# An attention norm's affine steps on GpSimd, its unit rows on ScalarE, and the skip term as first summand of y

### What is the reference?

```python
def _L0_attn_ref(hidden_states, ln_weight, ln_bias, k_weight, q_weight, bias):
    ...
    x = (x - mu) * jax.lax.rsqrt(var + LN_EPS) * ln_weight + ln_bias
    Q = _l2_normalize(x)
    K = _l2_normalize(k_weight)
    s = jnp.clip(jnp.einsum('nh,ih->ni', Q, K), -1.0 + 1e-06, 1.0 - 1e-06)
    B = jnp.power(1.0 - jnp.arccos(s) / jnp.pi, TAU)
    X = jnp.einsum('ni,ih->nh', B, q_weight)
    X = _l2_normalize(X) + bias
    ...
def _L1_attn_ref(x, W_in, conv_w, conv_b, A_log, D, W_x, W_dt, b_dt, W_out):
    ...
    def step(h, inp):
        dt_t, Bs_t, x_t = inp
        h = h * jnp.exp(-A_exp[None] * dt_t[..., None]) + Bs_t[:, None, :]
        return (h, jnp.sum(h, axis=-1) + D * x_t)
    ...
    y = ys.transpose(1, 0, 2) * jax.nn.silu(z)
    return y @ W_out
...
x = _layernorm(x + _L0_attn_ref(x, ...), axis=-1)
x = _layernorm(x + _L0_ffn_ref(x, ...), axis=-1)
x = _layernorm(x + _L1_attn_ref(x, ...), axis=-1)
x = _layernorm(x + _L1_ffn_ref(x, ...), axis=-1)
```

### Which lines change?

The three affine steps of the attention's norm (times weight, plus bias, and the bias added to the residual) go from VectorE, where each was two halves, to GpSimd, where each is one operation on 1,024 columns after the adds of scans 18, 20 and 26. The multiplication by the reciprocal norm (unit rows) goes from VectorE to ScalarE, two tiles per iteration. The norm starts one iteration earlier. The skip term `XA * dsk` is no longer added at the end: for the first state of each half, VectorE issues `XA * dsk + HS` in the place of the memset, which starts the sum in `YX`. The add of the second state then reads `YX` in place of the first state's tile.

```diff
-        D_AT, A_AT = 0, 8
+        D_AT, A_AT = 0, 7
+        POOL_W, POOL_B, POOL_X = 18, 20, 26
...
+        def per_row(ap):
+
+            return ap[:, :].unsqueeze(1).to_broadcast([P, NT, H])
...
                 pool.wait_ge(sems["clear_done"], raised("clear_done", c, k + 1))
-                if n_ == 1:
-                    first = HS[:, (k - 1) % N_H, :]
+                if n_ > 1:
+                    pool.wait_ge(sems["y_sum_done"], raised("y_sum_done", c, pool_adds(k, shared) - 1))
+                g.tensor_tensor(out=YX[:, d, :], in0=YX[:, d, :], in1=HS[:, k % N_H, :], op=ALU.add)\
+                    .then_inc(sems["y_sum_done"], 1)
+
+            def affine(a, n):
+
+                pool.wait_ge(sems["xh_done"], raised("xh_done", a, 1))
+                if n == 0:
+                    g.tensor_tensor(out=XL[:, :, :], in0=XL[:, :, :], in1=per_row(lnw_bc), op=ALU.mult)\
+                        .then_inc(sems["xw_done"], 1)
+                elif n == 1:
+                    pool.wait_ge(sems["xw_done"], raised("xw_done", a, 1))
+                    g.tensor_tensor(out=XL[:, :, :], in0=XL[:, :, :], in1=per_row(lnb_bc), op=ALU.add)\
+                        .then_inc(sems["xln_done"], 1)
                 else:
-                    pool.wait_ge(sems["y_sum_done"], raised("y_sum_done", c, pool_adds(k, shared) - 1))
-                    first = YX[:, d, :]
-                g.tensor_tensor(out=YX[:, d, :], in0=first, in1=HS[:, k % N_H, :], op=ALU.add)\
-                    .then_inc(sems["y_sum_done"], 1)
+                    g.tensor_tensor(out=X[:, :, :], in0=X[:, :, :], in1=per_row(bias_bc), op=ALU.add)\
+                        .then_inc(sems["xbias_done"], 1)
...
                     for k in range(LEAD, NK):
-                        add_state(c, k, b is None)
+                        if c is not None:
+                            add_state(c, k, b is None)
+                        if a is not None and k in (POOL_W, POOL_B, POOL_X):
+                            affine(a, (POOL_W, POOL_B, POOL_X).index(k))
...
+            def unit_rows(a, n):
+
+                act.wait_ge(sems["rn_done"], raised("rn_done", a, 1))
+                for t in range(2 * n, 2 * n + 2):
+                    ins = s.activation(XL[:, t, :], XL[:, t, :], ACT.Copy, scale=rn[:, t:t + 1])
+                if n == 3:
+                    ins.then_inc(sems["qn_done"], 1)
...
-                        if a is not None and j == A_AT + 16:
+                        if a is not None and j == A_AT + 17:
                             act.wait_ge(sems["xln_done"], raised("xln_done", a, 1))
                             s.activation(SQA, XL[:, :, :], ACT.Square).then_inc(sems["sqA_done"], 1)
-                        if a is not None and j == A_AT + 18:
+                        if a is not None and j == A_AT + 19:
...
+                        if a is not None and 0 <= j - A_AT - 20 < 4:
+                            unit_rows(a, j - A_AT - 20)
...
-            def skip(c, d, shared):
+            def gate_z(c, d, shared):
 
                 dve.wait_ge(sems["y_sum_done"], raised("y_sum_done", c, pool_adds(NS * d + NS - 1, shared)))
-                ins = v.scalar_tensor_tensor(out=YX[:, d, :], in0=XA[:, d, :], scalar=dsk[:, d:d + 1],
-                                             in1=YX[:, d, :], op0=ALU.mult, op1=ALU.add)
...
                 if k == NS + NS // 2:
-                    skip(c, 0, shared)
-                    gate_z(c, 0)
+                    gate_z(c, 0, shared)
...
-                v.memset(clear_of[:, :], 0.0).then_inc(sems["clear_done"], 1)
+                d = k // NS
+                if k % NS == 0:
+                    v.scalar_tensor_tensor(out=YX[:, d, :], in0=XA[:, d, :], scalar=dsk[:, d:d + 1],
+                                           in1=HS[:, k % N_H, :], op0=ALU.mult, op1=ALU.add)\
+                        .then_inc(sems["clear_done"], 1)
+                else:
+                    v.memset(clear_of[:, :], 0.0).then_inc(sems["clear_done"], 1)
...
-                elif n in (11, 12, 13, 14):
-                    dve.wait_ge(sems["xh_done"], raised("xh_done", a, 1))
-                    h, row = n % 2, lnw_bc if n < 13 else lnb_bc
...
-                elif n in (15, 16):
-                    x = X[:, TPC * (n - 15):TPC * (n - 14), :]
-                    v.tensor_tensor(out=x, in0=x, in1=bias_bc[:, :].unsqueeze(1).to_broadcast([P, TPC, H]),
-                                    op=ALU.add).then_inc(sems["xbias_done"], 1)
-                elif n == 17:
+                elif n == 18:
                     dve.wait_ge(sems["sqA_done"], raised("sqA_done", a, 1))
...
-                elif 19 <= n < 23:
-                    dve.wait_ge(sems["rn_done"], raised("rn_done", a, 1))
-                    for t in range(2 * n - 38, 2 * n - 36):
-                        ins = v.tensor_scalar(XL[:, t, :], XL[:, t, :], rn[:, t:t + 1], None, ALU.mult)
-                    if n == 22:
-                        ins.then_inc(sems["qn_done"], 1)
...
-                                skip(c, ND - 1, b is None)
-                                gate_z(c, ND - 1)
+                                gate_z(c, ND - 1, b is None)
```

More of the change, by code:

```diff
@@ L228, in build_layer_stack @@
             ("x1_done", 1), ("x2_done", 1), ("x3_done", 1), ("x4_done", 1),
-            ("xh_done", 1), ("xbias_done", 2), ("nmrA_done", 1), ("nmrC_done", 1), ("nmrD_done", 1), ("xw_done", 1), ("xln_done", 1), ("sqA_done", 1),
+            ("xh_done", 1), ("xbias_done", 1), ("nmrA_done", 1), ("nmrC_done", 1), ("nmrD_done", 1), ("xw_done", 1), ("xln_done", 1), ("sqA_done", 1),
             ("n2_done", 2), ("rn_done", 2), ("qn_done", 1), ("qT_ps_done", 2), ("qT_done", 2),
@@ L241, in build_layer_stack @@
             ("spread_done", NK), ("dA_done", NK), ("scan_done", NK), ("clear_done", NK), ("y_sum_done", ND * NY),
-            ("yx_done", ND), ("yz_done", ND), ("oC_ps_done", 2), ("x2_kept", 1), ("yC_done", 1),
+            ("yz_done", ND), ("oC_ps_done", 2), ("x2_kept", 1), ("yC_done", 1),
             ("x3T_ps_done", 2), ("x3T_done", 2), ("lgD_ps_done", 1), ("mD_done", 1), ("exD_done", 1),
@@ L519, in add_state @@
                 pool.wait_ge(sems["clear_done"], raised("clear_done", c, k + 1))
-                if n_ == 1:
-                    first = HS[:, (k - 1) % N_H, :]
-                else:
-                    pool.wait_ge(sems["y_sum_done"], raised("y_sum_done", c, pool_adds(k, shared) - 1))
-                    first = YX[:, d, :]
-                g.tensor_tensor(out=YX[:, d, :], in0=first, in1=HS[:, k % N_H, :], op=ALU.add)\
-                    .then_inc(sems["y_sum_done"], 1)
+                if n_ > 1:
[11 more added lines that the diff above has]
+                        .then_inc(sems["xln_done"], 1)
+                else:
+                    g.tensor_tensor(out=X[:, :, :], in0=X[:, :, :], in1=per_row(bias_bc), op=ALU.add)\
+                        .then_inc(sems["xbias_done"], 1)
             def part(what, b, c=None, a=None, d=()):
-                if what == "mix_and_scan" and c is not None:
+                if what == "mix_and_scan":
                     for k in range(LEAD, NK):
-                        add_state(c, k, b is None)
+                        if c is not None:
+                            add_state(c, k, b is None)
+                        if a is not None and k in (POOL_W, POOL_B, POOL_X):
+                            affine(a, (POOL_W, POOL_B, POOL_X).index(k))
                 elif what == "scan_ahead":
@@ L875, in setup_rest @@
                 v.tensor_copy(parts[2], b2_r[:, :]).then_inc(setup_v, 1)
-            def skip(c, d, shared):
+            def gate_z(c, d, shared):
                 dve.wait_ge(sems["y_sum_done"], raised("y_sum_done", c, pool_adds(NS * d + NS - 1, shared)))
-                ins = v.scalar_tensor_tensor(out=YX[:, d, :], in0=XA[:, d, :], scalar=dsk[:, d:d + 1],
-                                             in1=YX[:, d, :], op0=ALU.mult, op1=ALU.add)
                 if shared:
-                    ins.then_inc(setup_v, 1)
+                    dve.wait_ge(pe_sum_done, pe_adds(NS * d + NS - 1))
+                    v.tensor_tensor(out=YX[:, d, :], in0=YX[:, d, :], in1=flat(PS[:, 2 * d:2 * d + 2, :]),
+                                    op=ALU.add).then_inc(setup_v, 1)
                     dve.wait_ge(setup_v, 10 + d)
[L885 to L891, removed]
                 v.tensor_tensor(out=YX[:, d, :], in0=YX[:, d, :], in1=ZS[:, d, :], op=ALU.mult)\
@@ L1063, in part @@
                     dve.wait_ge(sems["rn_done"], raised("rn_done", b, 2))
-                    dve.wait_ge(sems["xbias_done"], raised("xbias_done", b, 2))
+                    dve.wait_ge(sems["xbias_done"], raised("xbias_done", b, 1))
                     for t in range(NT):
```

### What did one profiled run look like?

How to read it: one execution, slowest core, us unless ns; L and a number is a source line. 1 busy time by engine, 2 the same in 40 slices (tenths; PEclk the granted TensorE clock), 3 DMA queues, 4 the chain that set the end, 5 groups by cost and what they waited for, 6 DMA issues and landing times.

```text
span 1799.1 us, 16053 instructions
## 1 busy us (share of the span) xinstructions
PE 1341.2 (75%) x5036; PEld 690.5 (38%) x5036; DVE 1407.5 (78%) x2594; ACT 992.7 (55%) x1312; POOL 636.1 (35%) x410
## 2 busy tenths in 40 slices
PE   2489688767878788787878787798878788776533
PEld 1333432344235622373236422472236423551123
DVE  4536889988998799879998799868997899519911
ACT  4344656375637566565738565665638564355312
POOL 1000046323642265234632355224532365243311
PEclk9589769986998788997999689986999699887756
DMA  7000000000000100010000000010000000020001
GB/s 195 12 0 1 12 1 1 1 11 24 1 0 11 36 1 24 2 45 1 24 0 23 24 24 0 8 39 1 23 1 25 11 24 1 12 59 12 12 23 35
DMA packets 53334, 34.12 MB, mean 19 GB/s; under 512 B 7145, under 2 KB 50072, under 8 KB 53248
## 3 DMA queue, kind: packets, MB, share of 16 engines
q1 hardware_dynamic: 49152, 25.05, 5.0%
q0 software_dynamic: 4096, 8.05, 1.5%
HBM read 20.32 MB, written 13.11 MB: 19 GB/s over the span
## 4 chain that ended last, share of the span: by engine, by line
PE 28%; issue 25%; DVE 24%; ACT 18%; POOL 2%; DMA 1%; DVEq 0%; SPq 0%; POOLq 0%; ACTq 0%
PE PS L1209 7%; PE PS L1230 5%; DVE wide L905 4%; DVE bst L808 3%; DVE hidden L986 3%; PE PS L1367 2%; PE PS L1407 2%; PE PS L1239 2%; PE PS L1193 2%; PE PS L1399 2%; ACT wide L697 2%; ACT wide L698 2%; ACT wide L707 1%; ACT wide L705 1%; PE PS L1292 1%
## 5 line engine op out<-in xcount | busy, mean ns | idle before, releaser
L905 DVE TENSOR_TENSOR_SCAN wide<-wide,PS 128x1024 f32<-128x1024 f32 x256 | 584.6, 2284 | 12.3 <-ACT wide L618 9.5
L525 POOL TENSOR_TENSOR XS<-XS,wide 128x1024 f32<-128x1024 f32 x210 | 419.2, 1996 | 302.1 <-DVE clear_of L917 302.1
L1209 PE MATMUL PS<-XT,w1b_s 128*128 128x512 f32 x512 | 323.9, 719 | 0.0
L647 ACT ACTIVATE hidden<-PS,b_s 128x512 f32<-128x512 f32 x256 | 174.7, 683 | 245.3 <-DVE hidden L986 172.3
L618 ACT ACTIVATE wide<-DT,nega 128x1024 f32<-128x1024 f32 x256 | 289.7, 1138 | 27.8 <-DVE wide L905 26.9
L1230 PE MATMUL PS<-hidden,w2b_s 128*128 128x512 f32 x512 | 281.8, 637 | 11.1 <-DVE hidden L986 11.1
L986 DVE TENSOR_TENSOR hidden<-hidden,PS 128x512 f32<-128x512 f32 x256 | 170.2, 668 | 46.6 <-PE PS L1217 43.9
L1230 PEld LDWEIGHTS PS<-hidden,w2b_s 128*128 128x128 f32 x512 | 98.0, 199 | 145.2 <-issue 110.6
L1239 PE MATMUL PS<-bs3T,sel_bs 48*128 48x512 bf16 x512 | 112.9, 444 | 53.0 <-DVE wide L905 42.4
L540 POOL TENSOR_TENSOR DT<-DT,hidden 128x1024 f32<-128x1024 f32 x16 | 37.4, 2342 | 307.8 <-DVE DT L1128 242.4
L1217 PE MATMUL PS<-g3T,sel_gate 24*128 24x512 bf16 x128 | 52.1, 407 | 99.3 <-DVE hidden L986 92.5
(11 more groups left out here) (191 smaller groups left out, 2263.6 us busy)
## 6 DMA issues: line engine op xcount, KB each, us to landing
X<-_attn_hidden_states_dram SPq DMA_DIRECT2D x8, 512.0 KB, 4.1
XD<-slot_x SPq DMA_DIRECT2D x8, 512.0 KB, 5.0
slot_y<-Y SPq DMA_DIRECT2D x8, 512.0 KB, 3.2
out_dram<-Y SPq DMA_DIRECT2D x7, 512.0 KB, 3.5
w1d_s<-in_L_ffn_W_dram SPq DMA_DIRECT2D x1, 2048.0 KB
w2d_s<-in_L_ffn_W_dram SPq DMA_DIRECT2D x8, 256.0 KB
w1b_s<-in_L_ffn_W_dram SPq DMA_DIRECT2D x1, 1024.0 KB
w2b_s<-in_L_ffn_W_dram SPq DMA_DIRECT2D x8, 128.0 KB
```

The lines of the kernel that those rows point to most:

```text
L525: g.tensor_tensor(out=YX[:, d, :], in0=first, in1=HS[:, k % N_H, :], op=ALU.add)\
L647: s.activation(HR[:, j % 2, :], PS[:, Z0 + j % 2, :], ACT.Relu, bias=b1_s[:, e, f:f + 1]).then_inc(sems["relu_done"], 1)
L905: v.tensor_tensor_scan(HS[:, k % N_H, :], dA[:, k % N_A, :], flat(PS[:, bank:bank + 2, :]), 0.0, ALU.mult, ALU.add)\
L1209: m.matmul(PS[:, Z0 + j % 2, :], w1b_s[:, e, f * P:(f + 1) * P], XT1[:, h * CH:(h + 1) * CH], start=True, stop=True).then_inc(sems["z_ps_d ...
```

### What were the times without the change?

| | before |
|---|---|
| time, median of 3 runs | 1799.88 us (1798.31 to 1807.79) |
| the profiled execution: time / span | 1800.84 us / 1799.1 us |
| busy PE, DVE, ACT, POOL | 1341.2 (75%), 1407.5 (78%), 992.7 (55%), 636.1 us (35%) |
| chain that ended last, by engine | PE 28%, issue 25%, DVE 24%, ACT 18%, POOL 2% |
| mean granted TensorE clock | 0.844 of 2.4 GHz |

### What was expected?

VectorE was taken to bound the mix-and-scan stage; 3.6 + 1.2 + 2.0 - 1.2 = 5.6 us per sequence over six turns, about 34 us, less some 8 us, left 26 us: 1774 us, range 1759 to 1790, 0.81 faster.

### What happened to the run time?

The edit saved 1.6% of the run time.

The changed kernel takes 1772.84 us (median; 1769.24 to 1775.79), against 1799.16 us for the kernel before beside it (1798.31 to 1807.79). The ratio is 0.9839, with a 95% interval of 0.9807 to 0.9871: faster by 26 us by the medians. The two profiled executions have spans of 1773.3 and 1799.1 us, 25.8 us apart.

The account below looks back on a forecast made before the run.

Parts of the forecast that it names:

- VectorE bounds the stage, and a half affine step costs 0.60 us of an iteration: Mix-and-scan stage: VectorE busy 36.82 of 37.00 us; six affine pieces at 0.60 us each, 3.6 us per sequence.
- What takes back of that: Mix-and-scan loop: third GpSimd affine step overlaps the small VectorE operation after the square sum, up to 0.5 us lost.
- The foreseen wait of the small operation after the square sum: VectorE in the mix-and-scan loop: this operation overlaps the third GpSimd affine step, up to 0.5 us lost.
- The memset that ends an iteration might wait for GpSimd: VectorE loop: 18 waits of about 3.4 us lose 61 us against 34 won, about 1827 us; chance of slower 0.05.
- Unit rows: three times 0.4 us in the loop, and a last step of 1.67 us: VectorE loop: unit rows add 1.2 us over three iterations; the fourth takes 1.67 us, lasting until a GpSimd add ends.
- At the end of the stage the skip and the row step go: Stage end: gate waits only for the last GpSimd add; start moves from 931.67 to about 929.7, 2.0 us won.
- Moving the skip costs 1.2 us in the loop, less than it brings at the end: One skip operation moves to scans ahead, one into VectorE's full loop, giving back 1.2 us against 2.0 at the end.
- Small losses: Against the gain: GpSimd overlap up to 0.5 us, ScalarE rows 0.5 us, first sequence 2 us; some 8 us in all.
- ScalarE's two rows per iteration: ScalarE in the loop: two rows of 0.48 us beside a decay and a relu, costing 0.5 us after a busy iteration.
- The start: First sequence: it has no scans to hide the moved work in, 2 us lost.
- the two that fall in each turn: Losses in the loop: GpSimd step overlapping the small VectorE operation, up to 0.5 us, and ScalarE's two rows, 0.5 us.
- the 4 us that would have made the kernel slower: GpSimd affine steps: the broadcast operand might make each take 4 us instead of an add's 2; about 1827 us.

### Why the total came out as predicted, and which steps did not hold

The main cause is shown: the gain is VectorE time taken out of the loop of the mix-and-scan stage, which VectorE fills, and out of the way of the last gated product behind it. In the changed kernel a turn's loop is 2.74 us shorter and its end 1.06 us. With the affine steps alone on GpSimd the kernel took 1783.18 us, with the unit rows alone on ScalarE 1783.11 us, with both 1770.19 us, against 1799.96 us before; the changed kernel, which has the skip move on top, took 1772.84 us. The skip move wins nothing: alone it left the kernel at 1805.42 us, with a ratio of 1.0008 (0.9991 to 1.0025).

- *VectorE bounds the stage, and a half affine step costs 0.60 us of an iteration.* Right. Scans now start 2.79 us apart where they were 3.39 us apart. Six pieces were put at 3.6 us per turn; with the affine steps alone on GpSimd a turn's loop, waits for TensorE left out, became 2.65 us shorter (111.09 to 108.44).
- *What takes back of that.* The step that was missed: GpSimd, with its 2.35 us affine steps between the adds, lags, and the VectorE operation that closes the first half (the gate in the changed kernel) meets an add that still runs; it took 2.07 us instead of 1.23. The foreseen wait of the small operation after the square sum came too, at less than the 0.5 us set aside: its mean went from 172 to 412 ns. The stretched gate reads two tiles from SBUF. The Trainium skill, "SBUF — State Buffer", section "Who interferes with whom", says that a VectorE instruction with two SBUF inputs contends with a GpSimd instruction that reads SBUF, and that one with at most one, outside the two-port modes, does not. The trace agrees: scans (2.28 us) and gated products (0.66 us), each with one input in PSUM, and the memset (0.06 us) kept their times beside the same adds. The small operation and the old row step (1.67 us beside an add, 0.48 otherwise) read one tile each and were stretched all the same; whether they run in such a mode no run shows.
- *The memset that ends an iteration might wait for GpSimd, which would have made the kernel slower.* It did not; with GpSimd busy from 880.37 to 895.36 the scans kept their 2.79 us.
- *Unit rows: three times 0.4 us in the loop, and a last step of 1.67 us.* Right: with the rows alone moved, the loop became 1.17 us shorter (111.09 to 109.92), where 1.2 were foreseen. The last row step lasted until a GpSimd add was over and held back the last gated product; without it that product's chain through TensorE, ScalarE's copy and the turn of the unit rows starts earlier, and the end of the stage, from the last memset to the output product, fell from 5.94 to 4.88 us (from 5.81 in five of the six turns).
- *At the end of the stage the skip and the row step go, the gate then waits only for the last GpSimd add, and its start moves by 2.0 us.* The gate's start moved by 2.05 us against the last memset (4.24 to 2.19), as said, but the step failed in taking the gate for what sets the end. In a turn with an attention the output product follows on the turn of the unit rows, and that through TensorE and ScalarE on the last gated product. About half of what the gate gained ran into a longer lead on the product (0.48 us before, 1.47 after): the end became 1.06 us shorter, not 2.0, and all of it comes from the row step, since the end is 4.88 us with the rows alone moved, and 5.81 us in its shortest turns with the skip alone moved, as before.
- *Moving the skip costs 1.2 us in the loop, less than it brings at the end.* The cost was right: the loop is 1.16 us longer with the skip alone moved (112.25 against 111.09), and 1.03 us longer in the changed kernel than with the skip put back (108.35 against 107.32). The return is not there in turns with an attention. Over six turns the loss is some 6 us, which the run times don't resolve (1772.84 against 1770.19 us, intervals overlapping). In the last two turns, which have no attention and so no turn of unit rows, the changed stage is 0.18 and 0.40 us shorter.
- *Small losses.* ScalarE's two rows per iteration were put at 0.48 us each and took 0.39 on average; VectorE waited for no relu behind them, so the 0.5 us set aside did not come. The start was mis-sized: 2 us expected, 4.45 measured up to the first turn with scans; with the affine steps alone it is 2.93 us, with the unit rows alone nothing (217.57 against 217.61 us), with both 3.54.

The net of a turn was put at 5.6 us before losses and about 4.6 after the two that fall in each turn. Measured were 2.74 us in the loop (111.09 to 108.35) and 1.06 at the end (5.94 to 4.88), 3.80 in all. Six such turns make 22.8 us, and the start takes 4.45 back: some 18 us where the prediction's terms make about 26. The rest of the 25.8 us between the two traces lies where the prediction had no term: 3.1 us of shorter waits for TensorE in the six turns, 3.1 in a stretch ahead of the loop that holds no changed operation, and 1.2 in other stretches. How much of that rest belongs to the change and how much to the chance of TensorE's clock stays open, with one trace per kernel. So that the total came within 2 us of the forecast (1772.84 against 1774 us) is in part luck; that the gain comes from the affine steps and the unit rows is not.

### What carries over to other kernels?

Where an engine fills a loop, price each operation by the distance between the loop's anchors with and without it, and move it to an engine with room; here two such moves gave about 17 us each by the medians, and 30 us together. At the end of a stage, follow the chain back from the instruction that starts the next one before pricing what stands last: here the gate already ended 0.34 us or more ahead of the product that waits for it, so taking the 1.27 us skip from in front of it won nothing. When work is handed to GpSimd, look not only for room but for VectorE operations with two SBUF inputs that will meet it (here one went from 1.23 to 2.07 us).

### What did the runs show that was not expected?

Executions of one kernel differ by up to 12 us (1796.98 to 1808.99 with the skip alone moved), and the traces suggest where some of it comes from. That this explains the spread is not shown, since no two executions of one kernel were traced. In all six traces TensorE enters each mix-and-scan stage that holds a mixture at its lower clock (0.50 over the first 10 us from its first up product), and how soon it is granted the higher one varies by turn. Windows of the kernel after and then of the kernel before, early in that stage in the same turn (stretch, length, busy PE, PEld, DVE, ACT, POOL, then the granted clock as a share of full speed, DMA share, GB/s):

```profile
819.80:826.40 6.60, 6.60 (x11) 1.71 (x10) 6.60 (x10) 5.72 (x7) 4.00 (x2) 0.50 0.00 0
826.40:832.40 6.00, 6.00 (x11) 1.47 (x10) 3.36 (x6) 1.88 (x3) 2.00 (x1) 0.50 0.01 3
```

```profile
828.00:834.60 6.60, 6.60 (x11) 1.71 (x10) 6.60 (x9) 5.72 (x7) 4.34 (x2) 0.52 0.00 0
834.60:838.30 3.70, 3.70 (x11) 1.17 (x11) 3.45 (x7) 1.90 (x3) 1.99 (x1) 1.00 0.02 4
```

In the kernel before the first of its windows ran at 0.52 of full speed, which is almost all 1.2 GHz, and the next at 2.4 GHz. In the kernel after TensorE was just as busy in its first window, 6.60 of 6.60 us, but stayed at 1.2 GHz through the 6 us of the next, and VectorE, which had kept pace, was busy only 3.36 of those 6.00 us. The waits of VectorE for TensorE in a turn's loop go from 0 to 4.98 us in the six traces; over all turns they sum to 12.0 us before, 9.0 after and 21.4 with the unit rows alone moved. A change of a few microseconds per kernel drowns in them, and is better read from the loop with these waits left out.

The broadcast second operand of the affine steps costs GpSimd nothing of note: 2.35 us, against 2.34 us for the `DT` add of two full tiles; it is the running sum, at 2.00 us, that is quicker than either. So these steps did not come near the 4 us that would have made the kernel slower.
